# Batch 0's drain over five woven steps, and key-value sums in split form one step late

## What was changed

- The drain takes five woven steps in place of four. The first of them (`m == 0`) holds stats of three blocks and no routing; the routing of blocks 4 to 7 is in the four that follow. The square roots of the norms stand behind the values in ScalarE's order, so that the scales made in one step are used by the norms of the next. The values of block 8 are put between the norms of the last step of pass B.
- In nine blocks (0 to 6, 13 and 14) `add_kv` takes keys and values in two fp32r parts each: four products (high and low keys stacked in one weight load) in two instructions for each tile, in place of one fp32 product. VectorE makes both parts of the keys and the low values, ScalarE the high values. The sum of a block is put one step later, behind the next block's values; `rotate` waits for the split keys.
- `last_a` adds the two halves of `bank[7]` before it makes `kvd` and `kvl`.

```diff
...
+        khl = sb("khl", [P, TB, 2 * QK], F32R, c1)
+        vh, vl = sb("vh", [P, TB, H], F32R, c1), sb("vl", [P, TB, H], F32R, c1)
+        kv_b = prod[0][:, :, :, :].rearrange("p t h d -> p (t h d)")
...
         LAG = 4
...
                 step_b(m, m, stages(m))
-            for m in range(LAG):
-                step_both(NB + m, m, stages(NB + m))
-            for m in range(LAG, NB):
+            for m in range(WOV):
+                step_both(NB + m, m)
+            for m in range(WOV, NB):
                 step_a(NB + m, m)
...
+        def split(g):
+
+            return not NB <= g < NB + WOV and g % NB < NB - 1
+
...
 
...
-            def step_both(g, m, on):
+            def step_both(g, m):
                 normalise(g + 2)
+                if m == 1:
+                    weigh_rows(NB - 1)
                 heads(g + 1)
-                if on[1]:
-                    scatter(3, 0, 6)
-                    weigh_rows(g - 1)
-                    scatter(3, 6, HALF_SC)
-                else:
-                    scatter(3 + m // 2, m % 2 * HALF_SC, (m % 2 + 1) * HALF_SC)
+                scatter(3 + m // 2, m % 2 * HALF_SC, (m % 2 + 1) * HALF_SC)
 
...
@@ -720,6 +734,10 @@
             def step_a(g, m):
                 if m < NB - 1:
                     x_out(g + 1, 5)
+                if m > 0 and split(g - 1):
+                    act.wait_ge(p_kv, (g - 1) * TB)
+                    act.wait_ge(a_v, g * TB)
+                    nc.scalar.activation(vh[:, :, :], vt[(g - 1) % 2][:, :, :], ACT.Copy).then_inc(a_vh, 1)
...
             def last_a(b):
 
                 act.wait_ge(p_kv, (b + 1) * (NB * TB))
+                nc.scalar.activation(kv_b[0:QK, :], bank[7][QK:2 * QK, :], ACT.Copy).then_inc(a_kvb, 1)
+                act.wait_ge(d_kvs, b + 1)
                 for q in range(2):
-                    nc.scalar.activation(kvd[q * QK:(q + 1) * QK, :], bank[7][0:QK, :], ACT.Copy, scale=1.0 / S).then_inc(a_kvd, 1)
+                    nc.scalar.activation(kvd[q * QK:(q + 1) * QK, :], kv_b[QK:2 * QK, :], ACT.Copy, scale=1.0 / S).then_inc(a_kvd, 1)
 
...
+                    silu_u(NB, 2)
+                if on[1]:
                     scales(b, g)
                 if on[3]:
                     norm_3(g - 3)
-                if g == NB - 1:
-                    silu_u(NB, 2)
                 if on[2]:
                     norm_2(g - 2, on[3])
+                if g == NB - 1:
+                    values(NB, 0)
                 if on[1]:
                     norm_1(g - 1, on[2])
+                if g == NB - 1:
+                    values(NB, 1)
                 out_rows(g, on[1])
                 if g == NB - 1:
-                    for t in range(TB):
-                        values(NB, t)
+                    values(NB, 2)
+                    values(NB, 3)
                 if g == NB + 1:
                     split_w(0, 0)
...
+            def square_roots(last, n):
+
+                act.wait_ge(last, n)
+                nc.scalar.activation(sd_b[:, :], mv_b[:, :, 1], ACT.Sqrt, bias=eps[:, 0:1]).then_inc(a_root, 1)
+
+            def step_both(g, m):
+                r = g - WOV
+                if m == 0:
+                    x_out(g + 1, 5)
+                    query_high(g, m)
+                    silu_u(g + 1, 5)
+                    x_out(g + 2, 5)
+                    square_roots(d_st2, NB - 1)
+                    sqrt_x(g + 3)
+                    return
+                if m > 1:
+                    x_out(g + 1, 5)
+                if m < WOV:
+                    scales(0, g - 1)
+                if m == 1:
+                    norm_3(NB - 3)
+                    norm_2(NB - 2, True)
+                if m == 2:
+                    norm_2(NB - 1, True)
+                if m == 3:
+                    norm_3(NB - 2)
+                if m == 4:
+                    norm_3(NB - 1)
+                turn(r, 0)
+                if m == 1:
+                    norm_1(NB - 1, True)
+                silu_u(g + 1, 5)
+                values(g, 0)
+                values(g, 1)
                 query_high(g, m)
-                silu_u(g + 1, 5)
-                if m > 0:
-                    for t in range(TB):
-                        values(g, t)
-                expo(g - 4)
+                values(g, 2)
+                values(g, 3)
+                expo(r)
+                if m == 1:
+                    square_roots(d_st2, NB)
+                if m == 2:
+                    square_roots(d_st3, NB - 1)
+                if m == 3:
+                    square_roots(d_st3, NB)
                 sqrt_x(g + 3)
-                if on[2]:
-                    norm_2(g - 2, on[3])
-                if on[1]:
-                    norm_1(g - 1, on[2])
 
...
                 m = g % NB
                 if m >= 2:
 
-                    dve.wait_ge(p_kv, (g - 1) * TB)
+                    if split(g - 2):
+                        dve.wait_ge(d_kl, splits(g - 1))
+                    else:
+                        dve.wait_ge(p_kv, (g - 1) * TB)
                 a1, a2 = hd[:, :, :, 0:HALF], hd[:, :, :, HALF:QK]
                 c_, s_ = (w[:, bass.ds(m * TB, TB), :].unsqueeze(2).to_broadcast([P, TB, 4, HALF]) for w in (cos, sin))
...
+            def key_split(g):
+
+                k_ = hr[g % 2][:, :, 3, :]
+                dve.wait_ge(p_kv, g * TB)
+                nc.vector.tensor_copy(khl[:, :, 0:QK], k_).then_inc(d_kh, 1)
+                dve.wait_ge(d_kh, splits(g) + 1)
+                nc.vector.tensor_tensor(khl[:, :, QK:2 * QK], k_, khl[:, :, 0:QK].bitcast(F32), ALU.subtract).then_inc(d_kl, 1)
+
+            def value_low(g):
+
+                dve.wait_ge(a_vh, splits(g) + 1)
+                nc.vector.tensor_tensor(vl[:, :, :], vt[g % 2][:, :, :], vh[:, :, :].bitcast(F32), ALU.subtract).then_inc(d_vl, 1)
 
             def q_and_k(g):
...
             def step_a(g, m):
-                if g == NB + LAG:
+                if g == NB + WOV:
                     slots(NB - 1, 2, TB * E)
+                if m > 0 and split(g - 1):
+                    key_split(g - 1)
                 q_and_k(g)
                 q_low(g)
                 if m < NB - 3:
                     x_stats(g + 3)
+                if m > 0 and split(g - 1):
+                    value_low(g - 1)
                 if m < NB - 1:
                     rotate(g + 1)
...
             def last_a(b):
+                dve.wait_ge(a_kvb, b + 1)
+                nc.vector.tensor_tensor(kv_b[QK:2 * QK, :], bank[7][0:QK, :], kv_b[0:QK, :], ALU.add).then_inc(d_kvs, 1)
                 dve.wait_ge(a_kvd, b * 2 + 2)
-                nc.vector.scalar_tensor_tensor(kvl[QK:2 * QK, :], bank[7][0:QK, :], 1.0 / S, kvd[0:QK, :].bitcast(F32),
+                nc.vector.scalar_tensor_tensor(kvl[QK:2 * QK, :], kv_b[QK:2 * QK, :], 1.0 / S, kvd[0:QK, :].bitcast(F32),
                                                ALU.mult, ALU.subtract).then_inc(d_kvl, 1)
 
...
+            def step_both(g, m):
+                r = g - WOV
+                if m == 0:
+                    q_and_k(g)
+                    q_low(g)
+                    stats_3(NB - 3)
+                    stats_1(NB - 1)
+                    add_bias(NB - 2)
+                    stats_2(NB - 2)
+                    scores(g)
+                    x_stats(g + 3)
                     scales(0, g)
+                    rotate(g + 1)
+                    x_scale(g + 3)
+                    return
+                routing = Own(dve, o_rt, r * 10)
+                if m == 1:
+                    add_x(NB - 2, True)
+                if m == 2:
+                    stats_3(NB - 2)
+                if m > 1:
+                    slots(r - 1, 2, TB * E)
+                if m == 3:
+                    add_x(NB - 1, True)
+                    stats_3(NB - 1)
+                less_max(r, routing, 6, 0)
+                groups(r, routing)
+                if m == 1:
+                    add_bias(NB - 1)
+                    stats_2(NB - 1)
+                experts(routing)
                 q_and_k(g)
                 q_low(g)
-                less_max(g - 4, routing, 6, 0)
-                groups(g - 4, routing)
                 x_stats(g + 3)
                 rotate(g + 1)
-                experts(routing)
                 scores(g)
-                weights(g - 4)
-                if on[2]:
-                    add_x(g - 2, on[3])
+                if m < WOV - 1:
+                    scales(0, g)
                 x_scale(g + 3)
+                weights(r)
 
...
                 m = g % NB
                 if g == 0:
                     pe.wait_ge(s_dve, SET["gb"])
+                if not split(g):
+                    for t in range(TB):
+                        pe.wait_ge(a_v, g * TB + (t + 1))
+                        if m == 0 and t == 0:
+                            nc.tensor.matmul(bank[7][:, :], ones_r[QK:QK + 32, :], vb_r[QK:QK + 32, :], start=True, stop=False,
```

(149 more changed lines are left out.)

## The program it belongs to

```python
qk = _silu(x @ Wqk.T + bqk)
v = _silu(x @ Wv.T + bv)
heads = qk[..., None, :] * gamma + beta
quad_q, lin_q, quad_k, lin_k = (heads[..., i, :] for i in range(4))
quad_q, lin_q, quad_k, lin_k = map(_rope, (quad_q, lin_q, quad_k, lin_k))
...
attn = jax.nn.relu(quad_att) ** 2
quad_out = jnp.einsum('bgij,bgje->bgie', attn, vg)
lin_kv = jnp.einsum('bgnd,bgne->bde', lk, vg) / n
lin_out = jnp.einsum('bgnd,bde->bgne', lq, lin_kv)
...
out = gate * (qo + lo)
out = out @ Wo.T + bo
return _ln(out, ln2_w, ln2_b)
```

## Baseline

| | before |
|---|---|
| median of three runs | 1723.37 us |
| profiled execution, its own time | 1725.77 us |
| its span | 1724.0 us |
| mean granted TensorE clock | 0.963 of full |
| busy PE, DVE, ACT, POOL | 1576.4, 1002.1, 942.4, 967.0 us |

### One profiled run, no edit

The page is one execution under the profiler, slowest core; times in us unless marked ns, Lnnn a source line. Parts: engine busy times, 40 slices in busy tenths (PEclk is TensorE's granted clock), DMA queues, the critical chain, the costliest instruction groups (busy, mean ns, idle before and its releaser), DMA issues.

```text
span 1724.0 us, 30065 instructions
## 1 busy us (share of the span) xinstructions
PE 1576.4 (91%) x10831; PEld 1363.7 (79%) x10831; DVE 1002.1 (58%) x3034; ACT 942.4 (55%) x1740; POOL 967.0 (56%) x730
## 2 busy tenths in 40 slices
PE   5999999978999999899989999999999999999920
PEld 4555776754557777899989999999999999999920
DVE  5553248888941477776545555555555555555557
ACT  2663366554543656676445555555555555555545
POOL 3441015676885137544636777776776767776630
PEclk9999999977999999999999999999999999999965
DMA  4324144544556245464456767866876775766566
GB/s 162 129 104 177 74 147 167 189 150 157 216 183 237 88 158 178 148 196 150 131 197 167 159 151 160 178 152 152 195 179 154 194 158 153 163 148 142 115 174 245
DMA packets 176371, 279.11 MB, mean 162 GB/s; under 512 B 38459, under 2 KB 123879, under 8 KB 170589
## 3 DMA queue, kind: packets, MB, share of 16 engines
q1 hardware_dynamic: 107088, 193.91, 34.3%
q0 software_dynamic: 63168, 73.94, 20.4%
q10 hardware_dynamic: 5968, 9.34, 2.0%
HBM read 144.47 MB, written 186.52 MB: 192 GB/s over the span
## 4 chain that ended last, share of the span: by engine, by line
PE 71%; DVE 11%; ACT 8%; issue 4%; POOL 3%; DMA 3%; ACTq 0%; POOLq 0%; SPq 0%; DVEq 0%
PE bank L1522 14%; PE bank L1520 14%; PE bank L1521 14%; PE bank L1688 5%; PE bank L1578 5%; PE bank L1620 4%; PE bank L1738 3%; PE bank L1706 3%; PE bank L1552 2%; ACT yt L982 2%; DVE st L992 2%; ACT row L793 1%; PE bank L1725 1%; DVE x2r L1474 1%; PE bank L1541 1%
## 5 line engine op out<-in xcount | busy, mean ns | idle before, releaser
L641 POOL DMA_INDIRECT y_d<-eo,sx x320 | 501.8, 1568 | 237.6 <-ACT eo L952 123.1
L1520 PE MATMUL bank<-eh,wh 128*128 128x256 f32 x1536 | 451.5, 294 | 0.0
L1522 PE MATMUL bank<-eh,wl 128*128 128x256 f32 x1536 | 436.1, 284 | 0.0
L1521 PE MATMUL bank<-el,wh 128*128 128x256 f32 x1536 | 435.7, 284 | 0.0
L514 POOL DMA_INDIRECT xe_d<-row,dsti x256 | 270.4, 1056 | 106.1 <-issue 73.4
L1521 PEld LDWEIGHTS bank<-el,wh 128*128 128x128 f32 x1536 | 296.2, 193 | 0.0
L1520 PEld LDWEIGHTS bank<-eh,wh 128*128 128x128 f32 x1536 | 296.2, 193 | 0.0
L1522 PEld LDWEIGHTS bank<-eh,wl 128*128 128x128 f32 x1536 | 295.3, 192 | 0.0
L1171 DVE TENSOR_TENSOR hf<-bank,sa 128x512 f32<-128x512 f32 x192 | 132.3, 689 | 187.3 <-ACT sa L750 187.3
L750 ACT ACTIVATE sa<-bank 128x512 f32<-128x512 f32 x192 | 114.5, 597 | 219.4 <-PE bank L1522 219.3
L1520 PE MATMUL bank<-wh,hh 128*128 128x256 f32 x768 | 218.1, 284 | 1.4 <-DVE hl L1176 1.4
(11 more groups left out here) (198 smaller groups left out, 2799.0 us busy)
## 6 DMA issues: line engine op xcount, KB each, us to landing
xg<-xe_d SPq DMA_DIRECT2D x160, 289.0 KB, 3.3
wld<-in_w SPq DMA_DIRECT2D x96, 256.0 KB, 4.8
vt_d<-vt SPq DMA_DIRECT2D x16, 1024.0 KB, 3.9
vt<-vt_d SPq DMA_DIRECT2D x16, 1024.0 KB, 7.7
xa<-in_x SPq DMA_DIRECT2D x16, 512.0 KB, 4.1
xt_d<-xt SPq DMA_DIRECT2D x16, 512.0 KB, 3.7
xt<-xt_d SPq DMA_DIRECT2D x16, 512.0 KB, 5.4
xb<-in_x SPq DMA_DIRECT2D x16, 512.0 KB, 5.4
```

The lines of the kernel that those rows point to most:

```text
L641: pool.indirect_dma_start(y_d, bass.IndirectOffsetOnAxis(ap=sx[buf][:, t, 0:1], axis=0), eo[buf][:, t, :], None, bounds_check=NT - 1, oob_ ...
L1520: nc.tensor.matmul(dst_, ah, bh, start=start, stop=False, **kw)
L1521: nc.tensor.matmul(dst_, ah, bl, start=False, stop=False, **kw)
L1522: return nc.tensor.matmul(dst_, al, bh, start=False, stop=stop, **kw)
```

## Timing with the edit

Run time went up by 0.84%.

The changed kernel takes 1739.65 us (median of 8 runs, 1733.97 to 1745.12); the kernel before took 1725.73 us beside it (8 runs, 1722.96 to 1730.05). The ratio is 1.0084, 95% interval 1.0068 to 1.0100, so it is 12 to 17 us slower. The profiled execution is at the low end of its runs: 1734.84 us, against 1725.77 us before. Its span is 9.0 us longer.

What follows compares the result with a forecast made beforehand. The prediction took TensorE to bound pass A of batch 0 and VectorE to be busy nearly all the drain. Gains of 2 us from split sums and 6 us from the drain summed to 8 us: 1715 us, range 1703 to 1725.

Steps and rivals of the forecast that it cites:

- Price of a split sum: Pass A of batch 0: 0.25 us per fp32r product, 2.0 us for a block's eight, 1.6 us less, 14 us over nine blocks.
- The ring: Early steps of batch 0's pass A: the loop from stats to next load closes in 15.9 to 16.6 us; five steps gain nothing.
- its four terms: Stats 1.9 us, low values 2.0 to 2.7, six rotation operations 4, rotation's end to next stats 8.1.
- I count 2 us gained, both batches together: Net gain of the split sums, most of the 14 us over nine blocks being expected not to arrive.
- Waits of the transposes: In steps other than the five early ones, transposes wait about 1 us for the scores of the block before.
- The extra copy and add at the end of a batch: End of a batch: costs 0.5 us behind the gates.
- the second mis-sized term: Drain: most VectorE idle time goes with the roots behind the values, its work stays; 6 us gained.
- The waits named: Drain: ScalarE waits 18.8 us for variances; VectorE waits 5.3 and 3.5 us on ScalarE and POOL; most VectorE idle goes.
- the new wait for norms and logits: Drain: a new wait opens in the second woven step; no size given.

## Looking back

### Why the prediction was wrong

The forecast was 1715 us, 8 us less; the measured time is 12 to 17 us more. The main cause is the split key-value sums, held one step late. With them alone the kernel takes 1.0066 times the time before (1.0044 to 1.0089), with the new drain alone, five woven steps in place of four, 1.0016 times (1.0002 to 1.0029). Inside the split sums the largest cost shown is VectorE's low values: with three quarters of them left out, the last sum of batch 0 starts 100.4 us in place of 108.7 us after the input transposes of block 2, and the whole is 2 to 6 us slower than before in place of 12 to 17.

- Price of a split sum: eight fp32r products were put at 2.0 us for one block's fp32 sum of 3.58 us. The trace shows them 0.23 us apart, 2.1 us in all behind a wait. This step was right. The Trainium skill, FP8 and Floating Point Precision, TensorE Precision Notes, puts true fp32 at 4 passes through the array. The trace agrees, with 0.895 us for an fp32 product (3.58 us for four) and 0.23 us for an fp32r one.
- The ring: an input's stats, the low values, the rotation, the scores and their scale, the normalisation and the next load each wait for the one before. It was forecast to close in 15.9 to 16.6 us (its four terms as stated add up to 16.0 to 16.7), so that the early steps gain nothing. Measured: 16.24 us a step, for 15.8 us before. The mechanism was right.
- The step that failed is the term "I count 2 us gained, both batches together" for all that the split sums do. In the profiled execution they lost 8.0 us: 1.3 us in pass A of batch 0, 3.5 us in the last two steps of pass A of batch 1, and 1.2 and 2.0 us at the start of pass B. In pass A of batch 0 three steps of the ring at 16.24 us and a first one of 17.2 us cost 2.7 us, which the later steps gave back only in part.
- Waits of the transposes once the sum is gone from ahead of them: forecast at about 1 us each, for the scores. They were 0.45 to 0.8 us for the scores, and 3.14 us in the last step of batch 1 for a thing that the forecast left out: the heads of the last block stand behind eight scatters on GpSimd. Behind that wait the granted clock fell to 0.75 over 5 us, and the values took 8.07 us in place of 7.03. With the scatters moved behind the heads these two steps take 28.1 us in place of 31.9 us, the wait is 0.80 us and the clock stays at 1.00.
- A term missing from the sum: the load that pass B begins with waits for the last but one sum, and this now comes one step late. The load and the last store then run together, the store takes 9.6 us to land in place of 4.1 at most, and the gates wait 0.85 us in batch 0 and 1.7 us in batch 1. This is nearly all of the 1.2 and 2.0 us: with the load of the inputs freed from that sum, batch 0 takes 18.0 us from the last sum to the first output projection, for 19.1 us with the whole change and 17.9 us before. The extra copy and add at the end of a batch, forecast at 0.5 us, thus cost 0.1 us.
- The drain, the second mis-sized term: forecast to gain 6 us from VectorE's idle time. The waits named did go, and the new wait for norms and logits that was foreseen did open, but it took 7.7 us: in the woven steps VectorE is idle for 15.4 us with the drain alone, for 12.4 us before. The stretch from the last input transposes in pass B to those of block 14 takes 137.7 us with the drain alone, for 136.6 us before; one step later the two kernels are level. Nothing of the 6 us arrived.
- What stays open: the profiled execution is 9 us longer than before, the median 14 us. In three other profiles with the split sums, which were taken with the old drain, with the load freed and with the scatters moved, TensorE ran in part at the lower clock behind the new waits (granted 0.66 to 0.70 from 150 to 155 us), and pass A of batch 0 took 1.7 us longer than in the profiled execution of the whole change. That one was lucky in this place. Whether such falls make up the remaining 5 us no run settles.

### What to carry to other kernels

Work taken off TensorE is worth what the other engines' ring leaves of it: when the preparation of its operands moves to VectorE, follow that engine's order once around, through buffers and loads, before counting the saving. A product that looks like pure cost may be what covers the latency between two others; look at what waits when it leaves its place. When a result is made one step late, list every wait on it, those in the DMA queue's program too.

### What the runs showed of the hardware

VectorE and GpSimd excluded each other. In the kernel with two input buffers, the low values of a block on VectorE, an operation with two operands in SBUF, take 2.3 us alone and 4.43 us when they start 0.07 us after a GpSimd operation of 2.36 us; GpSimd's takes 4.47 us when VectorE's started 0.05 us earlier. The second one finishes about its own length behind the end of the first. The Trainium skill, SBUF — State Buffer, Who interferes with whom, says that a VectorE instruction with two SBUF inputs contends with a GpSimd instruction that reads SBUF, and that issue order decides who blocks. The trace agrees, in both orders. With the drain alone, a VectorE operation of 128x32 elements took 5.30 us, from 386.83 us on, while three GpSimd operations ran one straight behind the other up to 392.09 us.

TensorE's clock fell in places where it had not in the kernel before. With the split sums alone the granted clock was 0.70 over 5 us behind two waits of 0.79 us, and 16 matmul records of 512 columns then took 8.66 us in place of 7.03. Two waits of 0.80 and 0.79 us at the same place in the profile of the whole change left the clock at 1.00, so it does not happen each time.
